# One-hots of the ranking stage laid out tile by node instead of node by tile

### What does this kernel compute?

```python
scores = jnp.einsum('ehd,ehd->eh', q[row], k[col]) / jnp.sqrt(jnp.float32(HEAD_DIM))
scores = scores + edge_emb @ eb_w.T + eb_b
seg_max = jax.ops.segment_max(scores, row, num_segments=n)
exp_scores = jnp.exp(scores - seg_max[row])
seg_sum = jax.ops.segment_sum(exp_scores, row, num_segments=n)
attn = exp_scores / (seg_sum[row] + 1e-10)
weighted_v = attn[..., None] * v[col]
out = jax.ops.segment_sum(weighted_v, row, num_segments=n)
...
x = _layernorm(x + out.reshape(n, HIDDEN) @ out_w.T + out_b, axis=-1)
```

### What was edited?

A second counting row, `iota_r` (128 wide, bf16), is made in the constants. The ranking stage compares it, repeated for each tile, with the edge's node and bucket numbers, repeated along the node. Its one-hots are stored [tile, node] and no longer [node, tile]; all readers in that stage follow. The prepare stage keeps its helper and its layout.

```diff
+            "iota_r": sb("iota_r", [P, P], BF16),
...
+            dve.tensor_copy(c["iota_r"][:], c["iota"][:])
...
+def tile_hots(dve, c, r, hot_lo, hot_hi, s, hot_ready):
+
+    at = ds(s * G, G)
+    dve.tensor_tensor(hot_lo, bcast(c["iota_r"][:], 1, G), bcast(r["lo"][:, at], 2, P), ALU.is_equal)
+    dve.tensor_tensor(hot_hi, bcast(c["iota_r"][:, 0:BC], 1, G), bcast(r["hi"][:, at], 2, BC), ALU.is_equal).then_inc(hot_ready, 1)
...
-        hot_lo = sb("hot_lo", [P, 2, P, G], BF16)
-        hot_hi = sb("hot_hi", [P, 2, BC, G], BF16)
+        hot_lo = sb("hot_lo", [P, 2, G, P], BF16)
+        hot_hi = sb("hot_hi", [P, 2, G, BC], BF16)
...
-                    mm = pe.transpose(turn_ps[:, t, :], hot_lo[:, u, :, t], c["identb"][:])
+                    mm = pe.transpose(turn_ps[:, t, :], hot_lo[:, u, t, :], c["identb"][:])
...
-                    mm = pe.matmul(table[:, t + 1:, :], hot_lo[:, u, :, t], bcast(hot_hi[:, u, :, t], 1, G - t),
+                    mm = pe.matmul(table[:, t + 1:, :], hot_lo[:, u, t, :], bcast(hot_hi[:, u, t, :], 1, G - t),
...
-                    mm = pe.matmul(o, before[:, u, t, :], hot_hi[:, u, :, t], start=False, stop=True)
+                    mm = pe.matmul(o, before[:, u, t, :], hot_hi[:, u, t, :], start=False, stop=True)
...
-                                  hot_hi[:, u].rearrange("p b t -> p t b"), ALU.mult).then_inc(picked_ready, 1)
+                                  hot_hi[:, u], ALU.mult).then_inc(picked_ready, 1)
...
-                    one_hots(dve, c, r, hot_lo[:, u], hot_hi[:, u], s + 2, hot_ready)
+                    tile_hots(dve, c, r, hot_lo[:, u], hot_hi[:, u], s + 2, hot_ready)
...
-                one_hots(dve, c, r, hot_lo[:, s], hot_hi[:, s], s, hot_ready)
+                tile_hots(dve, c, r, hot_lo[:, s], hot_hi[:, s], s, hot_ready)
```

### What did one profiled run look like?

How to read it: one execution, slowest core, us unless ns; L and a number is a source line. 1 busy time by engine, 2 the same in 40 slices (tenths; PEclk the granted TensorE clock), 3 DMA queues, 4 the chain that set the end, 5 groups by cost and what they waited for, 6 DMA issues and landing times. The chain is left out here.

```text
span 3214.6 us, 55395 instructions
## 1 busy us (share of the span) xinstructions
PE 2378.7 (74%) x15474; PEld 1825.5 (57%) x15475; DVE 1699.4 (53%) x4581; ACT 1026.4 (32%) x2249; POOL 1963.3 (61%) x1841
## 2 busy tenths in 40 slices
PE   5889998888998989888366666666766666666514
PEld 4766666666666666566255555555555555555413
DVE  6764434433443434343266666666666666666575
ACT  0002222222222222222244444444444444444303
POOL 4224666666666666666566666666666666666475
PEclk9998888888888787977566665665555656666655
DMA  4112111111111111111233333333333333333423
GB/s 180 50 42 63 51 44 45 50 45 50 45 51 44 51 44 51 44 51 30 54 85 84 84 84 84 84 85 83 84 84 83 84 83 84 84 84 84 61 47 93
DMA packets 143792, 217.95 MB, mean 68 GB/s; under 512 B 40177, under 2 KB 100511, under 8 KB 143485
## 3 DMA queue, kind: packets, MB, share of 16 engines
q0 software_dynamic: 70528, 133.75, 17.9%
q1 hardware_dynamic: 60203, 74.08, 8.3%
q10 hardware_dynamic: 13018, 9.60, 1.2%
HBM read 188.81 MB, written 28.48 MB: 68 GB/s over the span
## 5 line engine op out<-in xcount | busy, mean ns | idle before, releaser
L972 POOL DMA_INDIRECT attend_kv<-kv_rows,attend_rec x880 | 940.2, 1068 | 546.6 <-DMA attend_kv<-kv_rows,attend_rec 304.0
L672 POOL DMA_INDIRECT sorted_records<-rank_record,rank_row x832 | 844.6, 1015 | 472.7 <-issue 230.8
L1118 ACT CAST attend_hot<-attend_hot_b 128x1024 f32<-128x1024 bf16 x110 | 224.1, 2037 | 702.1 <-PE attend_sum_ps L1023 697.0
L1023 PE MATMUL attend_sum_ps<-attend_wv,attend_hot 128*128 128x136 f32 x1760 | 423.0, 415 | 3.2 <-DVE attend_wv L1171 3.2
L1229 DVE TENSOR_TENSOR attend_prod<-attend_q_ps,attend_kv 128x512 f32<-128x512 f32 x220 | 150.8, 691 | 463.3 <-DMA attend_kv<-kv_rows,attend_rec 455.7
L1023 PEld LDWEIGHTS attend_sum_ps<-attend_wv,attend_hot 128*128 128x128 f32 x1760 | 379.2, 308 | 15.5 <-issue 3.6
L1053 PE MATMUL attend_seg_ps<-ident,attend_score 128*64 128x128 f32 x110 | 42.4, 386 | 438.8 <-DVE attend_score L1239 438.8
L702 PE MATMUL rank_next_ps<-rank_hot_hi,rank_hot_lo 128*128 128x416 bf16 (+3 forms) x832 | 365.6, 598 | 0.0
L1034 PE MATMUL attend_q_ps<-q,attend_hot_t 128*128 x2640 | 338.5, 298 | 0.6 <-issue 0.4
L1034 PEld LDWEIGHTS attend_q_ps<-q,attend_hot_t 128*128 128x128 bf16 x2640 | 278.9, 127 | 39.1 <-issue 1.2
L1053 PEld LDWEIGHTS attend_seg_ps<-ident,attend_score 128*64 128x64 f32 x110 | 14.0, 128 | 464.0 <-issue 464.0
(11 more groups left out here) (261 smaller groups left out, 4456.5 us busy)
## 6 DMA issues: line engine op xcount, KB each, us to landing
rank_edges<-in_edge_attr SPq DMA_DIRECT2D x103, 512.0 KB
attend_kv<-kv_rows,attend_rec POOLq DMA_INDIRECT x880
sorted_records<-rank_record,rank_row POOLq DMA_INDIRECT x832
sorted_records<-prepare_blank POOLq DMA_DIRECT2D x8, 888.0 KB, 12.2
attend_rec<-sorted_records SPq DMA_DIRECT2D x110, 64.0 KB, 1.9
merge_rows<-prepare_zero POOLq DMA_DIRECT2D x2, 1800.0 KB, 24.9
kv_rows<-prepare_kv_out ACTq DMA_DIRECT2D x9, 320.0 KB
finish_add<-merge_rows SPq DMA_DIRECT2D x1, 2880.0 KB, 14.4
```

What stands on the lines that cost most here:

```text
L672: pool.indirect_dma_start(rec_dram[:, :], bass.IndirectOffsetOnAxis(ap=row[:, u, t:t + 1], axis=0), record[:, u, t, :], None).then_inc(sca ...
L972: pool.indirect_dma_start(kv[:, v, t, :], None, kv_dram[:, :], bass.IndirectOffsetOnAxis(ap=rec[:, v, t, H + 2:H + 3], axis=0)).then_inc(k ...
L1023: mm = pe.matmul(sum_ps[:, bank, i * W:(i + 1) * W], hot[:, u, t, :], wv[:, u, t, :], start=True, stop=True)
L1118: act.copy(hot[:, u], hot_b[:].rearrange("p n t -> p t n")).then_inc(hot_ready, 1)
```

### What were the times without the change?

| | before |
|---|---|
| time, median of three | 3219.54 us |
| profiled execution, its own time | 3216.29 us |
| its span | 3214.6 us |
| TensorE busy in the span | 2378.7 us (74%) |
| VectorE busy | 1699.4 us (53%) |
| ScalarE busy | 1026.4 us (32%) |
| GpSimd busy | 1963.3 us (61%) |
| between 700 and 1000 us: TensorE, VectorE, GpSimd busy | 269.35, 119.80, 195.96 us |
| granted TensorE clock in that stretch | 0.81 of full speed |

### What was expected?

GpSimd's scatter issues were taken to set the pace. A stretch longer by 0.52 us over some 103 steps, 54 us, less a few for moved edge loads, made +50 us: 3270 us, range 3215 to 3285.

### Did it help?

The edit cost 0.85% of the run time.

The changed kernel takes 3247.72 us (median of eight, 3244.23 to 3249.31) against 3220.57 us for the kernel before in the same comparison. The ratio is 1.0085, with a 95% interval of 1.0074 to 1.0096: 27 us slower. The forecast was slower by about 50 us, 3270 us, with 3215 to 3285 us as its range.

What follows compares the result with a forecast made beforehand.

Steps and rivals of the forecast that it cites:

- one issue a step is stretched until the one-hot ends: GpSimd's scatters: an issue meeting VectorE's low one-hot waits for its end, stretching to 1.44 us against 0.97 us.
- the repeated element costs the pairing of 16-bit elements: VectorE's low one-hot: one input repeats an element along the innermost dimension, so it takes 1.21 us instead of 0.69.
- the stretch grows by 0.52 us in some 103 steps, 54 us: GpSimd's scatter issues: the slower one-hot lengthens the stretched issue by 0.52 us a step, 54 us in all.
- strongest way to the other side: Shifted rhythm, one-hot too late to hold the issue: 3172 us if in all steps, about 3222 in half; faster 0.10.
- TensorE's and VectorE's cheaper work counts for nothing: TensorE's contiguous reads save 2 us or more a step, VectorE's product gets cheaper; GpSimd awaits neither, so nothing counted.
- such loads: Edge loads that move away from the scatters' landings may give a few us back.
- A kernel with no stretch at all in the old layout: Scatter steps: losing today's stretch of 0.46 us in all steps would give 3172 us.

### Why the prediction came out right, and what in it was off

The main cause of the loss is that VectorE's low one-hot holds a scatter issue of GpSimd. In the ranking stage GpSimd's 832 scatter issues set the pace. In the new layout the one-hot, a comparison that VectorE does once a step, sets a counting row against one number repeated along the innermost dimension; it takes 1.22 us and no longer 0.69, with both inputs in SBUF, and an issue that meets it ends about 0.84 us after the one-hot does: 1.94 us in place of 1.43. All issues together took 844.6 us before and 877.2 after. With the same layout and equally long one-hots, but their keys (the node and bucket numbers) read from PSUM, no issue was longer than 1.08 us, all issues took 806.9 us, and the kernel took 3164.39 us against 3247.72; some 9 of these 83 us lie in the attention stage and are not explained.

**That one issue a step is stretched until the one-hot ends: right.** The forecast read it from one overlap in the ranking stage and one in the attention stage. The old layout with only the one-hots slowed, the low one to 1.22 us, took 3276.74 us, 54 us more than the kernel before, and its issues took 53.4 us longer. Not every step has it: it is 89 of 104 in the kernel before. With its keys in PSUM and nothing stretched, the old layout's issues took 37.5 us less (844.6 to 807.1), where the forecast had counted 48. The Trainium skill, "SBUF — State Buffer", section "Who interferes with whom", states that a VectorE instruction with two SBUF inputs contends with a GpSimd instruction that reads SBUF; the traces agree, with 1.94 us with two such inputs and 0.97 with one.

**That the repeated element costs the pairing of 16-bit elements, and so makes the one-hot as slow as an f32 operation of its size: right.** The forecast had 1.21 us; 1225 ns is the median of all 104. By the Trainium skill, "Vector Engine (DVE) Microarchitecture Reference", section 5.1, such an operand runs at one element a cycle; the trace agrees.

**That the stretch grows by 0.52 us in some 103 steps, 54 us: too large.** This was the mis-sized term. All issues together took 32.6 us longer. The growth per held issue was as forecast (1.42 to 1.94 us in the median), but in the changed kernel the landing that releases VectorE's one-hots came late in 41 of 104 steps (4 before), and there the one-hot mostly slipped past the issue: the stretch was 0.42 us in the mean in these steps and 0.92 in the others. The forecast had a one-hot that starts too late as its strongest way to the other side, without saying what would set it off. It was the load of edges: TensorE frees the edge buffer earlier now, and with a load issued about 1.3 us ahead of the last issue's end the landing is seen some 2.4 to 2.9 us after that end and not 1.28. In all 41 steps a load was issued 0.2 to 2.4 us ahead. With the load held back until the next one-hot was being turned, no landing was late and the issues took 897.2 us.

**That TensorE's and VectorE's cheaper work counts for nothing: wrong.** Nobody in GpSimd's loop waits for it, but it moves the loads of edges, and these move the landings. GpSimd's wait for the first four scatters of a step fell from 215.8 to 203.4 us: 15 steps waited over 2 us before, 14 of them with a load issued 0.9 to 3.2 us ahead of the fourth issue's end, and only one does now. That gave 12.4 us back, where the forecast, which named such loads, had allowed about four. With nothing held in either kernel, keys in PSUM, the new layout took 3164.39 us and the old one 3187.19: the layout alone is worth 22.8 us, and their waits for landings, 203.6 and 235.6 us, show where it comes from. A kernel with no stretch at all in the old layout, which the forecast put at 3172 us, is this one of 3187.19.

**The sum.** 32.6 us of longer issues, less 12.4 us of waits, plus 4.3 us of gaps make 24.5 us, and the scatters as a whole took 24.1 us longer. The forecast's 54 less 4 is over by 21 us on the first term and by 8 on the second, both to the same side; that the time still lies well inside its range of 3215 to 3285 us owes something to the width of the range. The span grew by 29.2 us; from the start of the last gather of the attention stage to the end it grew from 175.6 to 179.2 us. The layout is not shown to be the cause: the two experiments with the old layout have 178.8 and 179.4 us there.

### What carries over to other kernels?

Where GpSimd's indirect DMA issues set the pace, look at what VectorE does beside each issue: here the low one-hot with two SBUF inputs held the issue until 0.84 us after its own end, so its own length counted on a path that it is not on, and moving its small input to PSUM took that away in both layouts. Before a layout is changed for TensorE's reads, ask whether the writer then repeats one element along the innermost dimension, and who pays if its time nearly doubles (0.69 to 1.22 us here). An engine that nobody waits for can still time the loads, and a load issued beside an awaited landing put it off by one to two microseconds here (1.28 us to between 2.3 and 3.3 in most of the late steps).

### What did the runs show of the hardware?

- TensorE's products whose one-hots are read at a gap of 16 bytes took 598 ns in the mean and 264 contiguously, and their weight loads 146 and 97 ns. The widest product (416 columns) fell from 898 to 340 ns.
- The granted clock between 700 and 1000 us fell from 0.81 to 0.76 of full speed; it is a mixture of the 1.2 and the 2.4 GHz level, and it fell where TensorE had come to wait more (432.5 us for the one-hots). The bias products, which the change leaves alone, rose from 332 to 384 ns in the mean (busy 271.8 to 332.6 us). At either level they kept their time, about 275 ns at 2.4 GHz and 425 at 1.2, but of their 1664 records 597 lay wholly in stretches of the lower level before and 1131 do now. The products with gaps of the narrow forms took the same at both levels (275 ns for 52 columns, 372 for 104).
- VectorE's product with the one-hot of 416 elements took 904 ns with one input read at a gap of 16 bytes and 591 without it.
- VectorE's three small operations that follow the one-hots took 0.16 us each before. In the changed kernel they took 0.39, 0.33 and 0.27 us in 87 of 104 steps, and in these they end with GpSimd's issue; with the keys in PSUM, where no issue is held, they took 0.17 us in nearly all steps. So GpSimd seems to hold VectorE in its turn; no run was made to test it.
